# Another order for the weight chunks, the warm-up, the value rows and the late statistics of a cross-attention and FFN kernel

## The edit

The warm-up is 76, 24 and 16 steps instead of 48, 44 and 20. GpSimd places no value rows any more: ScalarE issues the first four placements and the sync engine the others. GpSimd quantizes chunk 1 before it makes the lower part of the projection weights, and VectorE takes the maxima of chunks 0 and 1 earlier. The later chunks move: tile 1 has two of them and tile 5 none. In a tile VectorE does a whole chunk before the attention's normalisation, where it did half a chunk on either side of it, and prepares the FFN's input after that. ScalarE makes the upper part of the projection weights ahead of tile 1's exponentials. Scores of tiles 2 and 3 wait for fewer parts of q. The statistics of the last two tiles for the second layernorm come after the FFN's tile 2.

```diff
-        W_BANK, W_START_BANK = 3, 7
+        W_BANK, W_START_BANK = 3, T1_BANKS[TILES - 1]
-        WQ_AT = {0: 2, 1: 3, 2: 4, 3: 5, 4: 6, 5: 7}
+        WQ_AT = {0: (2,), 1: (3, 4), 2: (5,), 3: (6,), 4: (7,)}
-        WARM_UP = (48, 44, 20)
+        ACT_PLACES = 4
+        WARM_UP = (76, 24, 16)
...
             split_b()
-            place_values()
             quantize_weights(0)
-
+            quantize_weights(1)
             pool.wait_ge(wp_hi_ready, 1)
             nc.gpsimd.tensor_tensor(wp_lo[:], wp_raw, wp_hi[:].bitcast(F32), ALU.subtract).then_inc(wp_lo_ready, 1)
-            quantize_weights(1)
...
-                if t == 1:
+                if t == 3:
                     rstd2(TILES // 2 - 1)
...
+            act.wait_ge(v_rows_ready, 1)
+            act.wait_ge(zeroed, 7)
+            for c, r, k, n, h, slot in runs[:ACT_PLACES]:
+                nc.scalar.dma_start(vals[r:r + n, c, slot], v_rows[k:k + n, h]).then_inc(vals_placed_act, 16)
             exponentials(0, 0, 1)
...
+                if t == 0:
+                    act.wait_ge(wp_loaded, 16)
+                    nc.scalar.copy(wp_hi[:], wp_raw).then_inc(wp_hi_ready, 1)
                 if more:
                     exponentials(t + 1, 0, 2)
                 if t == 0:
-                    act.wait_ge(wp_loaded, 16)
-                    nc.scalar.copy(wp_hi[:], wp_raw).then_inc(wp_hi_ready, 1)
                     exponentials(t + 1, 2, 1)
...
             lower_q(0, 1, 1)
+            weight_maxima(0, 0)
+            weight_maxima(0, 1)
+            scale_weights(0)
             bias_added(0, 0)
             maxima(0, 0)
-            for hf in range(2):
-                weight_maxima(0, hf)
+            weight_maxima(1, 0)
             lower_q(0, 2, 2)
-            scale_weights(0)
             lower_q(0, 3, 3)
+            weight_maxima(1, 1)
+            scale_weights(1)
             lower_xn(QT)
...
             lower_xn(QT + 3)
-            weight_maxima(1, 0)
-            weight_maxima(1, 1)
-            scale_weights(1)
...
-                if t in WQ_AT:
-                    weight_maxima(WQ_AT[t], 0)
+                chunk, *more_chunks = WQ_AT.get(t, (None,))
+                if chunk is not None:
+                    weight_maxima(chunk, 0)
+                    weight_maxima(chunk, 1)
+                    scale_weights(chunk)
+                invert_sums(t)
                 normalize_o(t)
-                if t in WQ_AT:
-                    weight_maxima(WQ_AT[t], 1)
-                    scale_weights(WQ_AT[t])
+                for i in PREP_AT.get(t, ()):
+                    prepare_x(i)
...
-            stats2(TILES - 2)
-            moments2(TILES - 2)
...
-                    residual(TILES - 1)
-                    stats2(TILES - 1)
-                    moments2(TILES - 1)
...
+                if t == 2:
+                    for i in (TILES - 2, TILES - 1):
+                        stats2(i)
+                    for i in (TILES - 2, TILES - 1):
+                        moments2(i)
...
-                pe.wait_ge(q_lo_ready, 2 * hf + 2 if t == 0 else G if t == 1 else G + 2 if t == 2 else 2 * G)
+                pe.wait_ge(q_lo_ready, 2 * hf + 2 if t == 0 else G if t == 1 else G + 1 + hf if t == 2 else G + 3 + hf if t == 3 else 2 * G)
...
-            transpose_xn(QT + 3)
             scores(0, 1)
             scores(1, 0)
+            pe.wait_ge(wchunk_mag, 2)
+            transpose_xn(QT + 3)
...
-                    pe.wait_ge(xn_lo_ready, TILES)
+                    pe.wait_ge(xn_lo_ready, TILES - 1)
...
-                if t == 0:
-                    pe.wait_ge(wchunk_mag, 2)
+                else:
+                    pe.wait_ge(xn_lo_ready, TILES)
                 products(t, 2)
```

More of the change, by code:

```diff
@@ L134, in xattn_ffn @@
         nmr2 = sb("nmr2", [P, TILES], F32)
-        xam = sb("xam", [P, XB], F32)
+        xam = sb("xam", [P, 2, XB], F32)
         xmag = sb("xmag", [P, 2, XB], F32)
@@ L189, in xattn_ffn @@
         bias_loaded = [sem(f"bias_loaded{i}") for i in range(2)]
-        vals_placed, vals_placed_pool = sem("vals_placed"), sem("vals_placed_pool")
+        vals_placed, vals_placed_act = sem("vals_placed"), sem("vals_placed_act")
         wq_hi_ready, wq_lo_ready = sem("wq_hi_ready"), sem("wq_lo_ready")
@@ L218, in xattn_ffn @@
         Q_AT = {0: (0, 1), 1: (2, 3)}
-        WQ_AT = {0: 2, 1: 3, 2: 4, 3: 5, 4: 6, 5: 7}
+        WQ_AT = {0: (2,), 1: (3, 4), 2: (5,), 3: (6,), 4: (7,)}
         NORM_AT = {3: 0, 4: 1, 5: 2, 6: 3}
-        PREP_AT = {4: 0, 5: 1, 6: 2, 7: 3}
+        PREP_AT = {4: (0,), 5: (1,), 6: (2,), 7: (3,)}
+        Q_BANKS = (0, 2)
         T3_AT = {5: 0, 6: 1}
-        WARM_UP = (48, 44, 20)
-        LAST_EARLY, AM_FIRST = 3, 2
+        ACT_PLACES = 4
+        WARM_UP = (76, 24, 16)
+        XAM_FIRST, AM_FIRST = 2, 3
         def u_pair(t, hf):
@@ L302, in place_values @@
                 sp.wait_ge(zeroed, 7)
-                for c, r, k, n, h, slot in runs[0::2]:
+                for c, r, k, n, h, slot in runs[ACT_PLACES:]:
                     sp.dma_start(vals[r:r + n, c, slot], v_rows[k:k + n, h]).then_inc(vals_placed, 16)
@@ L376, in rstd1 @@
                 nc.gpsimd.tensor_tensor(rs1[:, tiles], ve1[:, tiles], neg_half[:], ALU.pow).then_inc(ln1_rstd, 1)
[L378 to L382, removed]
             def quantize_weights(c):
@@ L452, in _ @@
                     rstd2((t - 3) // 2)
-                if t in PREP_AT:
-                    quantize_x(PREP_AT[t])
-                if t in WQ_AT:
-                    quantize_weights(WQ_AT[t])
+                for i in PREP_AT.get(t, ()):
+                    quantize_x(i)
+                for c in WQ_AT.get(t, ()):
+                    quantize_weights(c)
             def quantize_hidden(t, hf):
@@ L587, in _ @@
                 if t == 0:
-                    act.wait_ge(wp_loaded, 16)
-                    nc.scalar.copy(wp_hi[:], wp_raw).then_inc(wp_hi_ready, 1)
                     exponentials(t + 1, 2, 1)
                 for g in Q_AT.get(t, ()):
-                    evacuate_q(1, g, g % 2)
+                    evacuate_q(1, g, Q_BANKS[g % 2])
                 if t == 0:
@@ L674, in maxima, with invert_sums @@
                                         AX_X, ALU.max, negate=True).then_inc(max_ready, 1)
+            sums = rz[:].rearrange("p (b h) -> p b h", b=2)
+            def invert_sums(t):
+                dve.wait_ge(av_done, 2 * t + 2)
+                at_least(dve, o_ready, t)
+                nc.vector.reciprocal(sums, av[:, :, :, HD]).then_inc(rz_ready, 1)
             def normalize_o(t):
-                dve.wait_ge(av_done, 2 * t + 2)
-                sums = rz[:].rearrange("p (b h) -> p b h", b=2)
-                nc.vector.reciprocal(sums, av[:, :, :, HD]).then_inc(rz_ready, 1)
                 dve.wait_ge(rz_ready, t + 1)
@@ L704, in weight_maxima @@
                 dve.wait_ge(wchunk_loaded[c % 2][hf], 16 * (c // 2 + 1))
-                if c == 1:
-                    dve.wait_ge(xn_lo_ready, TILES)
+                at_least(dve, wchunk_mag, c)
                 nc.vector.tensor_reduce(w_maxima(c)[:, hf * (NB // 2):(hf + 1) * (NB // 2)],
@@ L730, in x_maxima @@
             def x_maxima(t):
-                return xam_early if t < LAST_EARLY else xam[:] if t == LAST_EARLY else xam_late
+                return xam_early if t < XAM_FIRST else xam[:, t % 2, :] if t < XAM_FIRST + 2 else xam_late
             def maxima_x(t):
@@ L746, in constants_x, with prepare_x @@
                                         ALU.mult).then_inc(x_mag, 1)
+            def prepare_x(t):
+                maxima_x(t)
+                exponents_x(t)
+                constants_x(t)
             def h_maxima(t, hf):
                 half = slice(hf * (NB // 2), (hf + 1) * (NB // 2))
-                return ham[:, half] if t < AM_FIRST else ham_late[:, half]
+                return ham[:, half] if 2 * t + hf < AM_FIRST else ham_late[:, half]
             def maxima_h(t, hf):
@@ L832, in _ @@
                     moments2(t - 2)
[L833 to L837, removed]
                 if last:
@@ L843, in _ @@
                     sums_h(0, 1)
-                if t in WQ_AT:
-                    weight_maxima(WQ_AT[t], 0)
+                chunk, *more_chunks = WQ_AT.get(t, (None,))
[4 more added lines that the diff above has]
+                invert_sums(t)
                 normalize_o(t)
-                if t in WQ_AT:
-                    weight_maxima(WQ_AT[t], 1)
-                    scale_weights(WQ_AT[t])
+                for i in PREP_AT.get(t, ()):
+                    prepare_x(i)
+                for c in more_chunks:
+                    weight_maxima(c, 0)
                 for g in Q_AT.get(t, ()):
-                    lower_q(1, g, g % 2)
+                    lower_q(1, g, Q_BANKS[g % 2])
+                for c in more_chunks:
+                    weight_maxima(c, 1)
+                    scale_weights(c)
                 if last:
@@ L876, in _ @@
```

(19 more changed lines are left out.)

## What the kernel has to compute

```python
qp = (q @ wq_w.T).reshape(B, N, H, D) * scale          # q = layernorm(x), 16 heads of 32
attn = softmax(einsum('bnhd,bmhd->bhnm', qp, kp) + attn_bias)   # 77 keys
x = x + einsum('bhnm,bmhd->bnhd', attn, vp).reshape(B, N, C) @ proj_w.T + proj_b
...
def block_quant(v, m_bits, bk):      # blocks of 32 along the last axis, 3 bits
    amax = max(abs(vb), axis=-1)
    scale = exp2(floor(log2(max(amax, tiny))) - m_bits)
    return round(vb / scale) * scale
h = gelu(block_quant(layernorm(x)) @ block_quant(w_fc).T + b_fc)     # 512 -> 2048
x = x + block_quant(h) @ block_quant(w_proj).T + b_proj              # 2048 -> 512
```

## Baseline

| | us |
|---|---|
| time, median of 3 runs (lowest to highest) | 215.81 (204.97 to 216.35) |
| the profiled execution's own time | 205.88 |
| its span on the slowest core | 204.1 |
| TensorE busy in it | 183.2 (90%) |
| VectorE busy | 152.6 (75%) |
| GpSimd busy | 135.3 (66%) |
| ScalarE busy | 97.7 (48%) |

### Its profile

How to read it: one execution, slowest core, us unless ns; L and a number is a source line. 1 busy time by engine, 2 the same in 40 slices (tenths; PEclk the granted TensorE clock), 3 DMA queues, 4 the chain that set the end, 5 groups by cost and what they waited for, 6 DMA issues and landing times.

```text
span 204.1 us, 4043 instructions; the slowest of 8 cores (200.9 to 204.1 us)
## 1 busy us (share of the span) xinstructions
PE 183.2 (90%) x1084; PEld 129.8 (64%) x1096; DVE 152.6 (75%) x270; ACT 97.7 (48%) x245; POOL 135.3 (66%) x135
## 2 busy tenths in 40 slices
PE   5499999969978999998979799999959999999993
PEld 5399858958767788787768685855424444444451
DVE  1677978699466559997998956698888889877831
ACT  2025415577346347567757678532805254153130
POOL 6450516860999995699979998550877967847440
PEclk9859999995899999999999999999999999999998
DMA  5999999139106999999993223022053262483521
GB/s 137 250 310 338 314 277 310 36 103 269 64 7 198 267 274 247 170 298 257 173 251 86 55 51 53 3 51 51 2 104 69 37 154 51 103 118 92 154 88 67
DMA packets 42375, 30.30 MB, mean 148 GB/s; under 512 B 33535, under 2 KB 34675, under 8 KB 42355
## 3 DMA queue, kind: packets, MB, share of 16 engines
q1 hardware_dynamic: 42163, 29.98, 59.4%
q0 software_dynamic: 192, 0.08, 0.2%
HBM read 19.91 MB, written 2.12 MB: 108 GB/s over the span
## 4 chain that ended last, share of the span: by engine, by line
PE 64%; DVE 17%; issue 13%; ACT 2%; DMA 2%; DVEq 1%; POOL 0%; SPq 0%; ACTq 0%; POOLq 0%
PE psum L1019 12%; PE psum L994 10%; PE psum L949 5%; PE psum L906 4%; PE psum L909 4%; PE psum L913 4%; PE psum L1028 3%; PE psum L938 3%; DVE psum L707 3%; DVE prob L663 2%; PE psum L896 2%; PE psum L966 2%; DMA x_all<-x 2%; PE psum L972 2%; PE psum L967 2%
## 5 line engine op out<-in xcount | busy, mean ns | idle before, releaser
L500 ACT ACTIVATE prob<-prob,nmx 128x77 f32<-128x77 f32 x128 | 34.0, 349 | 4.3 <-DVE nmx L672 4.3
L391 POOL TENSOR_TENSOR hid<-hid,hmag 128x1024 f32<-128x1024 f32 x16 | 30.6, 1915 | 6.1 <-DVE hmag L718 6.1
L467 POOL TENSOR_TENSOR hq<-hid,hmag 128x512 bf16<-128x512 f32 x24 | 24.7, 1048 | 12.8 <-DVE hid L773 12.5
L530 ACT ACTIVATE psum<-psum 128x512 f32<-128x512 f32 x32 | 18.6, 584 | 28.8 <-PE psum L994 28.7
L394 POOL TENSOR_TENSOR hq<-hid,hmag 128x1024 bf16<-128x1024 f32 x16 | 30.7, 1917 | 2.3
L994 PE MATMUL psum<-wfc_t,xn 128*128 128x512 bf16 x128 | 30.3, 380 | 0.0
L1019 PE MATMUL psum<-wpj_t,prob 128*128 128x512 bf16 x125 | 28.9, 379 | 0.3
L949 PE MATMUL psum<-pairs 124*128 124x66 f32 (+1 forms) x160 | 21.4, 279 | 2.1 <-DVE hmag L718 1.0
L949 PEld LDWEIGHTS psum<-pairs 124*128 124x128 f32 x160 | 20.2, 199 | 3.1 <-issue 2.9
L1019 PEld LDWEIGHTS psum<-wpj_t,prob 128*128 128x128 bf16 x128 | 12.5, 98 | 14.8
L994 PEld LDWEIGHTS psum<-wfc_t,xn 128*128 128x128 bf16 x128 | 11.5, 98 | 13.6 <-issue 2.3
(11 more groups left out here) (116 smaller groups left out, 355.7 us busy)
## 6 DMA issues: line engine op xcount, KB each, us to landing
bias_in<-bias SPq DMA_DIRECT2D x8, 616.0 KB, 6.5
hid<-w_fc SPq DMA_DIRECT2D x8, 512.0 KB, 8.4
hid<-w_proj SPq DMA_DIRECT2D x8, 512.0 KB, 5.4
x_all<-x SPq DMA_DIRECT2D x8, 256.0 KB, 7.8
out<-x_all SPq DMA_DIRECT2D x8, 256.0 KB, 2.3
wfc_t<-wk SPq DMA_DIRECT2D x1, 1024.0 KB, 9.4
wpj_t<-wq SPq DMA_DIRECT2D x2, 512.0 KB, 11.4
wfc_t<-wv SPq DMA_DIRECT2D x1, 1024.0 KB, 12.2
```

What stands on the lines that cost most here:

```text
L391: nc.gpsimd.tensor_tensor(w, w, magic, ALU.add).then_inc(wchunk_sum, 1)
L467: nc.gpsimd.tensor_tensor(by_block(hq[:, t % 2, part], XB), by_block(hid_slot[t % 3][:, part], XB), spread(hmag[:, t % 2, k * XB:(k + 1) * ...
L500: last = nc.scalar.activation(part, part, ACT.Exp, bias=nmx[:, t % 2, h:h + 1])
L530: nc.scalar.activation(u_bank(t, k), u_bank(t, k), ACT.Gelu).then_inc(gelu_ready, 1)
```

## Forecast, written ahead of the run

The prediction took TensorE to bound the kernel, with 64% of the chain that ended last. Gains of 1.3 + 0.5 + 1.0 + 1.0 + 0.8 = 4.6 us from 204.97 us gave 200.4 us, range 197.5 to 209.

## On the chip

New time over old: 1.0132, so slower.

The kernel was not faster. It took 207.51 us (median of 4 runs, 207.28 to 208.01). The kernel before took 210.58 us in the median of 4 runs (204.97 to 216.35); two of these, at about 216 us, lie apart from the others, and here as in the experiments the ratios leave such runs out; the other two took 204.97 and 205.35 us. The ratio is 1.0132, interval [1.0107, 1.0157]: 1.3% slower, where 200.4 us was forecast. The medians themselves, 207.51 and 205.16 us, are 2.35 us apart.

The account below looks back on a forecast made before the run.

Parts of the forecast that it names:

- Statistics moved behind tile 2 of the FFN free 0.9 us twice: Where the FFN begins, late second-layernorm statistics free 0.9 us twice; half is given back, so the gain is 0.8 us.
- The start: Ahead of the first queries: the projections start 1.3 to 1.9 us earlier, counted as 1.3 us in the sum.
- 28 more steps: Warm-up ahead of the first transposes: at 104 ns each they fill about 2.9 us of TensorE's idle time, keeping the clock up.
- Tile 0: First attention tile: shorter waits for weight chunk 1's constants, 0.5 us, and for q, 1.0 us.
- The wait for q: TensorE's 1.18 us wait ahead of the scores of tile 2; 1.0 us of gain counted.
- The wait for the chunk's constants: Products in tile 0 waited 1.00 us for weight chunk 1; becomes a wait of the last transposes, 0.5 us gain counted.
- the strongest way to slower: ScalarE's four placements and projection-weight copy delay tile 1 about 3 us, clock falls longer: 207.5 us; slower overall had chance 0.11.
- The chunk that left tile 5: Tile 5 without a weight chunk: VectorE saves two of 1.23 us and the scaling; TensorE can use about 1 us.

## Review

### Why the prediction was wrong

The main cause of the slowdown is two pieces of VectorE's work that the change puts at the turn from attention to the FFN. One is the preparation of the FFN's fourth input, its block maxima and the constants made from them; the other is the late statistics of the second layernorm. With that preparation put back ahead of the first hidden maxima, the kernel took 205.5 us instead of 207.5 (ratio to before 1.0019 instead of 1.0132). With the early statistics put back alone it took 206.4 us (1.0072), with both 203.4 us (0.9924). Moving only that preparation in the kernel before made it slower, 1.0117 with an interval from 1.0031 to 1.0203.

- **The step that was missing: the preparation in the last tile.** The forecast followed weight chunks and statistics, not the three small instructions that move behind the normalisation in tiles 4 to 7 (tiles are counted from 0). In tile 7 they had stood where VectorE was idle, with 1.97 us left before the first GELU's result; at their new place it has no idle time up to the residual that the last projection waits for. They cost 1.17 us themselves. GpSimd, started later by them, then works while VectorE makes the next constants, which take 0.87 us instead of 0.18. The two make 1.86 us, and the stretch from the transpose of the last output to the last projection grew by 1.88 us on the median core, from 3.26 to 5.14.

- **The step that failed: "Statistics moved behind tile 2 of the FFN free 0.9 us twice", with a gain of 0.8 us.** The sum took 0.8 us for half of twice 0.9, and the row behind it shows 0.69 us. They cost 1.5 us. The change puts them directly ahead of the first result (1.47 us from the start of one to the start of the other), and that result frees the PSUM bank that TensorE's next transpose needs: the wait there was 1.73 us, and 0.23 us with the statistics put back. What they freed was not on the chain: in the kernel before, the maxima behind them still waited 0.15 us for ScalarE, and in the changed kernel the wait ahead of the hidden layer of tile 3 was 1.26 us with either order. That it is shorter than the 2.42 us of before has another source, most likely a line of the change that the diff above leaves out and the forecast did not look at (`h_maxima` compares `2 * t + hf` instead of `t` with `AM_FIRST`): the maxima of the second half of hidden tile 1 lie in PSUM, and the constants made from them take 0.19 us where they took 1.02. That is 0.83 of the 1.16 us; another 0.35 us is a pause of VectorE before the exponents of the next input. This was read from the traces and not tried alone.

- **The start, forecast 1.3 to 1.9 us earlier, gave nothing.** The forecast priced 28 more steps at 104 ns each, read from the slowest core, where 44 warm-up steps ran at half clock. On five other cores of the same execution the 44 steps took 2.62 us, 60 ns each, and TensorE already waited 1.13 us for the second rows, so that more or fewer steps had nothing to win there. The clock had fallen ahead of these steps on three of eight cores. In the changed kernel it stayed up there, but fell behind the wait for the second rows, again on three cores. The median core began its queries at 19.09 us before and at 19.04 after.

- **Tile 0, forecast 1.5 us, gave 0.8.** The wait for q went, as forecast (1.0 us): tile 1 took 15.79 us instead of 16.88. The wait for the chunk's constants went from its place too, but more came ahead of it: the first products came 1.41 us later after the first queries. ScalarE's four placements took 4.00 us ahead of its exponentials there, and VectorE's half of chunk 1 stands ahead of the next rows; neither was put back alone, so how the 1.41 us divide is not shown. From the first queries to the output of tile 1 it is 50.3 us instead of 51.1 (sums of the stage medians). The forecast had named these placements as the strongest way to slower, with 207.5 us. That this is the time measured is luck: with the two pieces of VectorE's work put back the placements were still there, and the kernel was faster than before.

- **The chunk that left tile 5, forecast 1.0 us, cost 0.5.** Tiles 4 and 5 became 0.9 us shorter, but tiles 2 and 3 became 1.4 us longer, since a whole chunk now delays the rows that TensorE waits for (1.0 to 1.1 us). Tile 6 kept its 10.3 us: with GpSimd's scales late, TensorE waited 1.44 us for ScalarE. Half a chunk on either side of the normalisation gave tiles 2 and 3 back and lost it in tiles 4 and 5 (1.0145), and the preparation put back in all four tiles made tile 4 1.6 us longer and tile 6 0.85 us shorter (1.0120): in these tiles the order of VectorE's work mostly chose where TensorE waits.

- **The clock.** In the profile of before, behind TensorE's wait of 2.42 us, six of eight cores took 8.4 to 8.7 us for the next FFN tile, the other two 7.84; on the six the granted clock was 0.83 to 0.84 from 150 to 160 us, on the two 1.00. In the changed kernel all took 7.84 us. This gain of 0.8 us was not forecast, and the two losses above ate it. It is not wholly the change's: with only the preparation moved in the kernel before, a wait of 2.41 us was followed by a lower clock on one core of eight.

On the median core the account is: up to the output of tile 1 0.8 us gained, tiles 2 to 6 0.5 lost, the last projection 1.9 lost, the clock 0.8 gained; the late statistics took back what the shorter constants had gained. That makes about 0.8 us, and TensorE's work ended 1.0 us later (200.46 against 199.48 us). The measured loss is more, 2.35 us by the medians and 2.7 by the ratio. It is the slowest of eight cores each time, and which cores lose the clock changes from run to run: in the two profiled executions the slowest core's span differs by 1.5 us (205.6 and 204.1), the time by 1.8. How much of the rest lies there was not settled.

### What to carry to other kernels

Before an instruction is moved, find the idle time that it leaves and the one who waits behind its new place: 1.2 us of VectorE's work that had been free cost 1.9 us some six microseconds later in its order. Statistics or other work that nobody needs yet belongs behind the instruction that frees a bank, not ahead of it; here that order cost 1.5 us. And a wait or a clock level read from the slowest core is worth a look at the other cores, since the chain of one core can hold what the median has not.

### What the runs showed of the hardware

- A small VectorE operation from SBUF to SBUF (128 x 32, maxima to constants) took 0.18 us alone and 0.87 us when GpSimd was inside an operation on SBUF: it ended at 135.67 us, GpSimd's operation at 135.64 us. With its source in PSUM, the same operation took 0.19 us all 13 times on a core, beside GpSimd or not. The Trainium skill, page "SBUF — State Buffer", section "Who interferes with whom", says that VectorE and GpSimd share a pair of ports, and that in VectorE's two-port modes the one that comes second is blocked for the whole instruction of the other. This trace agrees in the end times; in which mode the operation ran, no run here shows.
- Placements of 8 to 20 KB issued from ScalarE held it for 1.00 us each (4 in 4.00 us); in the kernel before, GpSimd issued six of 3 to 20 KB in 3.31 us, 0.55 us each.
- The first 76 warm-up steps took 6.80 us, 89 ns each, on the slowest core of the changed kernel; and its 16 steps behind the wait of 2.25 us took 1.91 us, 119 ns each, at a granted clock of 0.50. Another core of the same execution took 1.06 us for them at 1.00, behind a wait of 2.25 us as well, so the length of the wait alone did not decide it. More steps ahead did not keep the clock up on every core.
